# Attention on TensorE: the mask product placed before the products with V

## What was changed

In each step the product that adds the mask is issued right after the last transpose, before the eight products with V; before, it came after them. It signals `qk_done` as before. The operations and their operands are the same.

```diff
                 if turning:
                     last_turn.then_inc(transposed, 1)
+                if scoring:
+                    pe.matmul(s_out[:, 0:BY_PE], mask_diag[:, :], m_in, start=False, stop=True).then_inc(qk_done, 1)
                 if adding:
                     contexts(h, i)
-                if scoring:
-                    pe.matmul(s_out[:, 0:BY_PE], mask_diag[:, :], m_in, start=False, stop=True).then_inc(qk_done, 1)
```

## The computation

```python
scores = jnp.einsum('bhqd,bhkd->bhqk', q / math.sqrt(HEAD_DIM), k)
scores = scores + attention_bias
scores = jnp.where(src_mask, -jnp.inf, scores.astype(jnp.float32))
probs = jax.nn.softmax(scores, axis=-1).astype(v.dtype)
ctx = jnp.einsum('bhqk,bhkd->bhqd', probs, v)
```

## Where the time went without the edit

| | before |
|---|---|
| time, median of 3 runs | 4352.74 us (4352.09 to 4357.05) |
| the profiled execution, its time | 4355.78 us |
| the profiled execution, its span | 4354.0 us |
| mean granted TensorE clock | 0.971 |
| from 1000 to 1600 us: PE busy | 599.64 of 600 us |
| the same stretch: PEld, DVE, ACT, POOL busy | 535.37, 490.41, 551.43, 546.27 us |
| the same stretch: granted clock, share of the DMA engines | 1.00, 0.83 |
| DVE L685 waiting for PE L852, 500 to 2900 us | 370.3 us in 1110 waits |

### One profiled run, no edit

How to read it: one execution, slowest core, us unless ns; L and a number is a source line. 1 busy time by engine, 2 the same in 40 slices (tenths; PEclk the granted TensorE clock), 3 DMA queues, 4 the chain that set the end, 5 groups by cost and what they waited for, 6 DMA issues and landing times. The chain is left out here.

```text
span 4354.0 us, 99578 instructions
## 1 busy us (share of the span) xinstructions
PE 4111.3 (94%) x35921; PEld 3458.4 (79%) x35921; DVE 2813.8 (65%) x7615; ACT 2842.6 (65%) x4057; POOL 2891.6 (66%) x2578
## 2 busy tenths in 40 slices
PE   7896999999999999999999999789999998699997
PEld 6674888888888888888888888667777776467676
DVE  5563888888888888888888888533223322766664
ACT  4443999999999999999999999543333332333432
POOL 5663999999999999999999999542322232434342
PEclk9997999999999999999999999899999998799999
DMA  6769878787888798887878787511111212101000
GB/s 216 239 225 307 274 256 273 261 274 260 269 267 268 267 310 273 259 273 259 274 258 274 258 269 265 191 20 43 45 41 45 46 50 88 39 23 46 30 30 20
DMA packets 272429, 803.63 MB, mean 185 GB/s; under 512 B 86656, under 2 KB 136336, under 8 KB 196624
## 3 DMA queue, kind: packets, MB, share of 16 engines
q1 hardware_dynamic: 270864, 784.94, 55.7%
q10 hardware_dynamic: 1152, 12.98, 0.7%
HBM read 703.07 MB, written 94.77 MB: 183 GB/s over the span
## 5 line engine op out<-in xcount | busy, mean ns | idle before, releaser
L674 POOL TENSOR_TENSOR b_low<-b_probs 128x512 f16<-128x512 f32 x1536 | 1578.1, 1042 | 213.7 <-ACT b_probs L766 159.4
L685 DVE CUSTOM_DVE_ANT_0 b_scores<-b_s_bank,b_scores 128x512 f32<-128x512 f32 x2048 | 1409.3, 688 | 466.3 <-PE b_s_bank L852 392.5
L766 ACT ACTIVATE b_probs<-b_t_bank 128x512 f32<-128x512 f32 x2048 | 1214.0, 593 | 206.9 <-PE b_t_bank L846 154.8
L759 ACT ACTIVATE b_scores<-b_scores,b_shift 128x1024 f32<-128x1024 f32 x1024 | 1169.2, 1142 | 20.6 <-DVE b_lifted L690 20.6
L846 PE MATMUL b_t_bank<-ident,b_scores 128*128 128x128 f32 x6144 | 1002.2, 272 | 0.0
L844 PE MATMUL b_s_bank<-b_kst,b_qst 128*128 128x512 f32 x2046 | 990.6, 484 | 11.2 <-DMA b_mask_add<-mask_add 6.1
L846 PEld LDWEIGHTS b_t_bank<-ident,b_scores 128*128 128x128 f32 x6144 | 794.6, 140 | 143.5 <-issue 0.2
L832 PE MATMUL b_o_bank<-b_vh,b_probs 128*128 128x99 bf16 x8192 | 890.6, 208 | 6.5 <-POOL b_low L674 6.5
L833 PE MATMUL b_o_bank<-b_vh,b_low 128*128 128x66 bf16 x8192 | 862.5, 193 | 0.0
L832 PEld LDWEIGHTS b_o_bank<-b_vh,b_probs 128*128 128x128 bf16 x8192 | 711.6, 97 | 7.2 <-POOL b_low L674 7.2
L833 PEld LDWEIGHTS b_o_bank<-b_vh,b_low 128*128 128x128 f16 x8192 | 664.8, 98 | 23.2
(11 more groups left out here) (225 smaller groups left out, 5762.1 us busy)
## 6 DMA issues: line engine op xcount, KB each, us to landing
b_scores<-in_fside SPq DMA_DIRECT2D x512, 1024.0 KB, 6.1
b_qst<-q SPq DMA_DIRECT2D x128, 256.0 KB, 6.5
b_kst<-k SPq DMA_DIRECT2D x128, 256.0 KB, 7.8
q<-a_parts SPq DMA_DIRECT2D x32, 512.0 KB, 5.1
k<-a_parts SPq DMA_DIRECT2D x32, 512.0 KB, 9.9
v<-a_v_out ACTq DMA_DIRECT2D x8, 1584.0 KB, 5.2
b_vh<-v SPq DMA_DIRECT2D x32, 396.0 KB, 6.9
a_x_in<-in_x SPq DMA_DIRECT2D x8, 1024.0 KB, 6.1
```

The costliest lines, as they stand in the source:

```text
L674: pool.tensor_tensor(low[t % 2][:, c, :], probs[t % 2][:, c, :], top[t % 2][:, c, :], ALU.subtract).then_inc(pool_low, 1)
L685: dve.tensor_tensor_reduce(scores[w][:, cols], s_bank[c % SB][:, :], scores[w][:, cols], -1.0, 3.0e38, ALU.add, ALU.min, chunk_min[w % 2][ ...
L759: act.activation(scores[w][:, cols], scores[w][:, cols], ACT.Exp, bias=shift[w][:, 0:1], scale=-1.0).then_inc(exp_done, 1)
L766: act.activation(probs[w % 2][:, c, :], t_bank[c][:, :], ACT.Copy).then_inc(copied, 1)
```

## A guess before measuring

The prediction took TensorE to bound the attention stage. A 72 us cost from the exposed transpose load less a 41 us gain from releasing VectorE earlier made +31 us, or 4383 us; it predicted 4380 us, range 4335 to 4420 us.

## Timing with the edit

New time over old: 1.006, so slower.

| | before | after |
|---|---|---|
| time, median | 4352.59 us (4352.09 to 4357.05, 4 runs) | 4379.32 us (4377.64 to 4382.06, 4 runs) |
| ratio to before, 95% interval | | 1.006 [1.0047, 1.0073] |
| profiled execution: time, span | 4355.78, 4354.0 us | 4379.84, 4378.0 us |
| mean granted TensorE clock | 0.971 | 0.973 |
| PE busy from 1000 to 1600 us | 599.64 of 600 us | 600.00 of 600 us |

The kernel became slower by 26.7 us, 0.6%, and the interval of the ratio lies wholly above 1. All the engines lost a little of their busy time in the same stretch except PE: the stage simply runs its steps more slowly. The clock is 1.00 in the stretch on both sides, so it has no part in this.

A forecast was written before the change was run, and what follows sets the result against it.

The forecast's parts named there:

- What bounds the stage: Attention stage: TensorE bounds it, its matmuls following without a gap; ScalarE and GpSimd do the same work and don't bind.
- The cost: First transpose directly behind a short V product: its fp32 weight load shows, about 0.035 us a step, 72 us in all.
- the slip: About 0.08 us lost in every four attention steps, because TensorE's score must wait for VectorE to finish with its bank.
- The rows that carried this term: End of the stage: first transpose 0.27 us behind a mask product, 0.30 behind a V product; next starts 0.11, 0.14 later.
- The gain: VectorE released about 0.30 us earlier in each step, which should remove the slip: 2048 steps x 0.02 = 41 us gained.
- The sum: Whole kernel: 72 us lost less 41 us gained, +31 us, giving 4383 us; 4380 us was predicted.
- The ways to another side: Other outcomes for the whole kernel: 4312 us or 4425 us; chances 0.20 faster, 0.12 same, 0.68 slower.
- the score's own load had absorbed the delay: Score's weight load takes up most of the first transpose's delay: only the 41 us gain left, 4312 us; no separate chance.
- the slip had stayed: Earlier release of VectorE does not remove the wait in the attention steps: kernel takes 4425 us; no separate chance.

## Afterwards

### Why the prediction was right

**What bounds the stage.** The prediction said TensorE, whose matmuls follow each other without a gap. This held. PE is busy 600.00 of 600 us after the change, and the other engines' busy time fell with the longer steps. Since records of matmuls overlap, the better evidence is in the times: making VectorE's step shorter in the new order changed nothing (4380.48 against 4379.32 us), while swapping two of TensorE's products took 28 us off.

**The cost, and the main cause of the result.** The prediction said that moving the mask product leaves the first transpose of each step directly behind a short product with V, so that its fp32 weight load shows, for about 0.035 us a step or 72 us. The place and the direction were right and the size was somewhat large. The first transpose went from 273 to 304 ns, and with VectorE's score operation cut from 689 to 558 ns in both orders, which takes away the slip, the old order took 4319.26 us and the new one 4380.48 us: 61 us, 0.030 us a step. This is the main cause of the measured outcome. That it hangs on the length of the product ahead is shown by making that product 99 instead of 66 columns, with the same work: the new order fell from 4379.32 to 4351.31 us, and the old order, where the mask product of 384 columns stands ahead, did not move measurably (4351.82 us). The rows that carried this term came from the very end of the stage, where the old kernel does nine steps without score and mask product. The first transpose of the first of them still stands behind a mask product and takes 0.27 us; in the next six (2777.09 to 2780.94 us) it stands behind a product with V and takes 0.30 to 0.31 us, which is what the whole stage then showed.

The slots ahead of the transpose and what shows of it add up to the same sum: 30 ns (66 columns) and 31 ns, 44 ns (99 columns) and 290 - 273 = 17 ns, 61 ns both times. By an estimate from these two points, about 61 ns of product ahead would hide all of it, and the mask product's 163 ns do. Why 61 ns and not the 141 ns of the load's own record is open.

The Trainium skill, page "TensorE: Matmul & The Clock Gate", section "Step-by-step: what each phase is for", says that TensorE pulls a weight load ahead of the matmul in flight, so that the next weights load while this matmul runs. The trace agrees: the transpose's load (0.14 us) starts at 1501.27 us together with the last product with V, not earlier, so that only this product can cover it. The Trainium skill, page "TensorE: Matmul & The Clock Gate", section "Weight-path perf modes — Fast Weight Load (FWL) and DoubleRow", says that the fast load is on for 128 weights of a type other than fp32. The trace agrees as far as it goes: a load of 128x128 takes 98 ns for the mask product in bf16 and 141 ns for the transpose in fp32.

What was not tried is a transpose of a 16-bit type in the same place. It is shown that the product directly ahead hides part of what the transpose costs, the more the longer it is. That this part is the weight load, and that its fp32 type makes it too long, is read from the records only.

**The gain.** The prediction said that a slip of 0.08 us in every four steps is VectorE's chain, and that releasing VectorE earlier is worth 41 us. The cause was right and the size again somewhat large. Making VectorE's score operation shorter in the old order alone gave 4353.54 - 4319.26 = 34 us, in the new order nothing, because all of the slip had gone: of the steps from 1000 to 2200 us, 254 of 1038 took 1.19 to 1.23 us before and 3 of 1026 after. The prediction did not say why it is one step in four. VectorE starts a tile's first chunk 0.62 us after the mask product and the others 0.52 us after it, and only the late one misses the score. The earlier release was thus worth far less than its 0.30 us: about 0.07 us once in four steps, and a few longer waits, is all there was to gain.

**The sum.** 72 - 41 = +31 us was forecast, 61 - 34 = 27 us is what the two terms measured, and the kernel itself moved by 4379.32 - 4352.59 = 26.7 us. The old order with VectorE's short operation still waited 2.1 us for VectorE in 1054 steps, by an estimate about 4 us in the whole kernel, so that both measured terms are low by that amount. Against them as measured, the forecast gain was too large by 7 us and the forecast cost by 11 us, and the errors nearly cancelled, which is luck. The cost of 0.035 us a step stands in no row: its rows give 0.03 us both times (0.30 against 0.27, 0.14 against 0.11), and 2048 x 0.03 = 61 us is what was measured. The slip of its rows was 1.1525 - 1.13 = 0.0225 us a step, or 46 us; it was rounded down to 0.02 us, and 34 us are 0.017 us a step. The sum came to 4383 us, and the forecast of 4380 us was rounded from it without a reason. The sizes were therefore less well known than the closeness of 4380 to 4379.32 us suggests.

**The ways to another side.** If the score's own load had absorbed the delay, the kernel would have taken 4312 us. It did not absorb it: from the first transpose to the second it was 0.35 us (1501.59 to 1501.94 us) before and is 0.38 us (1501.30 to 1501.68 us) after, with the score between them both times. If the slip had stayed, 4425 us; it went.

### What to carry to other kernels

Where TensorE is the bound, what stands directly ahead of an instruction with a slow weight load is a resource: put a product there that is long enough to cover the load, and move it only if something long enough takes its place. A wait that another engine has for TensorE is not the gain that an earlier signal brings. Count only the time that TensorE itself loses to that engine. The head and the tail of a pipelined loop often hold the very order that a change would make the rule, so look there for its price before building it.

### What the runs showed that was not expected

VectorE's waits for the mask product did not shrink when that product was issued about 0.3 us earlier: 357.4 us before, 370.8 us after. VectorE's idle time is whatever the step of the slower engine leaves over; it was the 0.08 us at the edge of its chain that counted.

Hiding went one for one to within about a nanosecond: with the 99-column product with V in place of the 66-column one ahead of it, the slot ahead is 44 instead of 30 ns, the transpose became 304 - 290 = 14 ns shorter, and 2048 x 14 ns = 28.7 us stands against 28.0 us measured. Swapping two products of the same sum is thus worth about as much as the whole change had cost, though only in the order where they stand ahead of the transpose. The two together, the moved mask product and the swap, only come back to the time before (4351.31 against 4353.54 us, ratio 0.9992 [0.9983, 1.0002]).
